# Cross-attention with an early mask branch, a reordered prologue and one query projection for both halves of the rows

### What does this kernel compute?

```python
B, T, S, DM, H, D, TOPK = 4, 256, 4096, 256, 16, 64, 32     # fp32; mask is B x S, all true in this case
def xattn(x, mem, mask, Wq, Wk, Wv, Wo, inv_temp):          # called with layernorm(x)
    q = heads(x @ Wq) * inv_temp                            # B, H, T, D
    k, v = heads(mem @ Wk), heads(mem @ Wv)                 # B, H, S, D
    scores = where(mask, q @ k.T / sqrt(D), -inf)
    full = softmax(scores)
    sparse = full * (scores >= top_k(scores, TOPK)[0][..., -1:])
    attn = sparse / (sum(sparse) + 1e-8)
    return (attn @ v).transpose().reshape(B, T, H * D) @ Wo
x = x + xattn(layernorm(x), ctx, ctx, mask, ...)
x = x + self_attention(layernorm(x), ...)
x = x + ffn(layernorm(x), ...)
```

### What was edited?

The mask counts are summed by a matmul with a column of ones, and DVE instead of POOL turns the sum into an integer. PE reads it and branches before the prologue, and the prologue is part of both copies. Its order is now a piece of keys, the two N, the queries of both halves, the second piece of keys. In the windows, X at `h` = 1 projects the 256 queries of the next pair at once, and ACT puts the second half aside; X at `h` = 0 has no projection, and ACT copies the half that was put aside to its place. SyncE no longer waits for X of `h` = 0 before it loads the next weights.

```diff
-PROLOGUE = [("N", 0, c) for c in range(2)] + [("Q", 0, 0), ("K", 1, 0), ("K", 1, 1)]
+PROLOGUE = [("K", 1, 0), ("N", 0, 0), ("N", 0, 1), ("Q", 0, 0), ("K", 1, 1)]
...
             if g + 1 < PAIRS:

                 sp.wait_ge(ring_full, at(g, ("K", 0, KVN - 1)) + 1)
-                sp.wait_ge(ring_free, at(g, ("X", 0, 0)) + 1)
                 load_weights((g + 1) % NB)
...
-        pool.wait_ge(missing_counted, 1)
-        pool.partition_all_reduce(missing_all[:], missing[:], RUNS, RMAX).then_inc(missing_step, 1)
-        pool.wait_ge(missing_step, 1)
-        pool.tensor_copy(missing_int[:, 0:1], missing_all[:]).then_inc(missing_ready, 1)
...
             .then_inc(missing_counted, 1)
+        dve.wait_ge(missing_summed, 1)
+        dve.tensor_copy(missing_int[:, 0:1], o_acc[0][0:1, 0:1]).then_inc(missing_ready, 1)
         dve.wait_ge(x_in, 16)
...
-        def take_q(half, src):
-            for head in range(2):
-                rows = slice(head * D, (head + 1) * D)
-                ins = act.activation(q_sb[rows, half, :], src[rows, :], ACT.Copy, scale=temps[rows, head:head + 1])
+        def take_q(src, second):
+
+            for half, dst in enumerate((q_sb[:, 0, :], second)):
+                for head in range(2):
+                    rows = slice(head * D, (head + 1) * D)
+                    ins = act.activation(dst[rows, :], src[rows, half * P:(half + 1) * P], ACT.Copy,
+                                         scale=temps[rows, head:head + 1])
...
-            if not isinstance(g, int) or g + h < PAIRS:
-                ins = take_q(1 - h, src[:, 256:256 + P])
+            if h and (not isinstance(g, int) or g + 1 < PAIRS):
+                ins = take_q(src[:, 256:256 + T], q_next[:])
+            if not h and (not isinstance(g, int) or 1 <= g < PAIRS):
+                ins = copy(q_sb[:, 1, :], q_next[:])
...
-        def project_q(g, half, dst):
-            row = (g // NB) * T + half * P
+        def project_q(g, dst):
+            row = (g // NB) * T
             for c in range(2):
                 last = pe.matmul(dst, wq_sb[:, c, :],
-                                 xnT[:, c, row:row + P] if isinstance(g, int) else xnT[:, c, bass.ds(row, P)],
+                                 xnT[:, c, row:row + T] if isinstance(g, int) else xnT[:, c, bass.ds(row, T)],
                                  start=(c == 0), stop=(c == 1))
...
+        def prologue():
+            for use in PROLOGUE:
+                kind, _, n = use
+                slot = slot_of(-1, use)
+                begin(-1, use)
+                if kind == "N":
+                    if n == 0:
+                        pe.wait_ge(ident_step, 3)
+                        pe.wait_ge(xn_ready, 1)
+                    turn_x(n, slot).then_inc(ring_full, 1)
+                elif kind == "Q":
+                    pe.wait_ge(ring_free, at(-1, ("N", 0, 1)) + 1)
+                    project_q(0, ring[slot][:, 0:T]).then_inc(ring_full, 1)
+                else:
+                    if n == 0:
+                        pe.wait_ge(weights_in, 48)
+                    need_context(0, n)
+                    project_k(n, slot).then_inc(ring_full, 1)
+            pe.wait_ge(ring_free, at(-1, ("Q", 0, 0)) + 1)
+            pe.wait_ge(pick_ready, 1)
+            pe.wait_ge(bias_ready, 1)
...
-            if not isinstance(g, int) or g + h < PAIRS:
-                if h:
-                    pe.wait_ge(weights_in, 48 * (g + 2))
-                ins = project_q(g + h, 1 - h, ring[slot][:, 256:256 + P])
+            if h and (not isinstance(g, int) or g + 1 < PAIRS):
+                pe.wait_ge(weights_in, 48 * (g + 2))
+                ins = project_q(g + 1, ring[slot][:, 256:256 + T])
...
         def all_pairs(with_mask):
+            prologue()
...
+        pe.wait_ge(ones_ready, 1)
+        pe.wait_ge(missing_counted, 1)
+        pe.matmul(o_acc[0][0:1, 0:1], ones[0:RUNS, :], missing[:], start=True, stop=True).then_inc(missing_summed, 1)
         pe.wait_ge(missing_ready, 1)
-        flag = pe.value_load(missing_int[0:1, 0:1], min_val=0, max_val=RUN)
+        flag = pe.value_load(missing_int[0:1, 0:1], min_val=0, max_val=B * S)
         with pe.If(flag):
             all_pairs(True)
```

More of the change, by code:

```diff
@@ L15 @@
 AX = mybir.AxisListType
-RMAX = bass.bass_isa.ReduceOp.max
 P = 128
@@ L81, in use_there @@
         return 0 <= g + h - 1 < PAIRS
-    return w <= UNIT_COUNT + 2
+    return 1 <= w <= UNIT_COUNT + 2
 def pair_uses():
@@ L153, in cross_attention @@
     q_sb = sb("q_x", [P, TT, P])
+    q_next = sb("q_next", [P, P])
     scores = sb("scores", [P, 2, 2, S])
@@ L182, in cross_attention @@
     missing = sb("missing", [RUNS, 1])
-    missing_all = sb("missing_all", [RUNS, 1])
-    missing_int = sb("missing_int", [RUNS, 2], I32)
+    missing_int = sb("missing_int", [1, 2], I32)
     spare = cand[:].rearrange("p a b n -> p (a b n)")
@@ L202, in cross_attention @@
     pick_ready, bias_ready, ones_ready = sem("pick_ready"), sem("bias_ready"), sem("ones_ready")
-    missing_counted, missing_step, missing_ready = sem("missing_counted"), sem("missing_step"), sem("missing_ready")
+    missing_counted, missing_summed, missing_ready = sem("missing_counted"), sem("missing_summed"), sem("missing_ready")
     ln_step, std_ready, xn_ready = sem("ln_step"), sem("std_ready"), sem("xn_ready")
@@ L490, in _ @@
             elif kind == "Q":
-                take_q(0, src[:, 0:P]).then_inc(ring_free, 1)
+                take_q(src[:, 0:T], q_sb[:, 1, :]).then_inc(ring_free, 1)
             else:
```

### What did one profiled run look like?

One profiled execution on the slowest core, in us unless ns is written; L12 is line 12 of the kernel. 1 busy time (PEld: TensorE's weight loads), 2 busy tenths in 40 slices (PEclk: granted clock), 3 DMA queues, 4 the chain that ended last, 5 costly groups with the idle time before them and its releaser, 6 DMA issues. The chain is left out here.

```text
span 2648.4 us, 69628 instructions
## 1 busy us (share of the span) xinstructions
PE 2536.4 (96%) x26068; PEld 1813.6 (68%) x26068; DVE 2067.3 (78%) x7770; ACT 2109.1 (80%) x3198; POOL 128.4 (5%) x276
## 2 busy tenths in 40 slices
PE   6999999999999999999999999999999999948887
PEld 3777777777777777777777777777777776735564
DVE  4877777888778787777778887777877777859777
ACT  4888888888888888888888888888888887826772
POOL 0000000000000000000000000000000000010000
PEclk9999999999999999999999999999999999967998
DMA  2000000020000000010000000100000000010000
GB/s 92 8 10 9 9 9 9 5 70 8 8 9 9 8 9 9 25 56 9 9 9 5 7 9 7 53 27 8 9 9 9 9 9 5 4 68 1 2 7 10
DMA packets 43889, 42.49 MB, mean 16 GB/s; under 512 B 24032, under 2 KB 38528, under 8 KB 43648
## 3 DMA queue, kind: packets, MB, share of 16 engines
q1 hardware_dynamic: 43648, 40.18, 4.9%
HBM read 39.12 MB, written 1.05 MB: 15 GB/s over the span
## 5 line engine op out<-in xcount | busy, mean ns | idle before, releaser
L360 DVE MAX8 cand<-scores 128x8 f32<-128x128 f32 x4096 | 825.5, 277 | 242.9 <-issue 242.8
L404 DVE SCALAR_TENSOR_TENSOR probs<-scores,top,probs 128x1024 f32<-128x1024 f32 x512 | 646.8, 1292 | 154.6 <-POOLq L307 154.6
L500 ACT ACTIVATE probs<-scores,neg_max 128x1024 f32<-128x1024 f32 x512 | 590.1, 1164 | 1.8 <-DVE neg_max L380 1.8
L476 ACT ACTIVATE scores<-ring 128x1024 f32<-128x1024 f32 x512 | 503.9, 1025 | 15.6 <-PE ring L635 7.4
L635 PE MATMUL ring<-keys,q_x 64*128 64x512 f32 x2048 | 510.0, 617 | 5.7 <-issue 5.7
L658 PE MATMUL o_acc<-pt,values 128*64 128x128 f32 x8192 | 506.5, 277 | 0.0
L476 ACT ACTIVATE pt<-ring 128x1024 f32<-128x1024 f32 x512 | 498.8, 1038 | 6.2 <-PE ring L650 6.2
L604 PE MATMUL ring<-wv_x,ctx_sb 128*128 128x128 f32 x4096 | 492.8, 279 | 0.1
L604 PEld LDWEIGHTS ring<-wv_x,ctx_sb 128*128 128x128 f32 x4096 | 468.5, 192 | 27.4 <-issue 26.4
L596 PE MATMUL ring<-ctx_sb,wk_x 128*128 128x512 f32 x1024 | 467.8, 600 | 0.0
L658 PEld LDWEIGHTS o_acc<-pt,values 128*64 128x64 f32 x8192 | 444.8, 137 | 17.3
(11 more groups left out here) (184 smaller groups left out, 1522.9 us busy)
## 6 DMA issues: line engine op xcount, KB each, us to landing
ctx_sb<-ctx_t SPq DMA_DIRECT2D x16, 1024.0 KB, 5.2
wq_x<-w_pack SPq DMA_DIRECT2D x32, 128.0 KB, 2.4
wk_x<-w_pack SPq DMA_DIRECT2D x32, 128.0 KB, 2.3
wv_x<-w_pack SPq DMA_DIRECT2D x32, 128.0 KB, 2.1
wo_x<-w_out SPq DMA_DIRECT2D x32, 128.0 KB, 2.0
x_sb<-x SPq DMA_DIRECT2D x1, 1024.0 KB, 5.6
out<-x_out SPq DMA_DIRECT2D x8, 128.0 KB, 1.7
gate_in<-w_gate SPq DMA_DIRECT2D x1, 768.0 KB, 6.6
```

Source lines behind the costliest of these rows:

```text
L360: last = dve.max(cand[:, h, head, 8 * k:8 * k + 8], scores[:, h, head, k * GRP:(k + 1) * GRP])
L404: dve.scalar_tensor_tensor(out=probs[:, head, chunk], in0=scores[:, par, head, chunk], scalar=top[:, par, head, TOPK - 1:TOPK], in1=probs[ ...
L476: return act.activation(dst, src, ACT.Copy)
L500: act.activation(probs[:, head, chunk], scores[:, par, head, chunk], ACT.Exp, bias=neg_max[:, par, head:head + 1], scale=float(D) ** -0.5, ...
```

### How fast was the old version?

| what | value |
|---|---|
| median of 3 runs | 2650.14 us (2649.21 to 2651.4) |
| the profiled execution's own time | 2650.19 us |
| its span | 2648.4 us |
| PE busy | 2536.4 us, 96% |
| PEld busy | 1813.6 us, 68% |
| DVE busy | 2067.3 us, 78% |
| ACT busy | 2109.1 us, 80% |
| POOL busy | 128.4 us, 5% |

### What did the forecast say?

PE was taken to bound the steady part, while at the start it waits. About 9 us from the start and 10 from the windows, 19 gained, gave 2632 us, range 2624 to 2642; faster by over 0.2% with chance 0.87.

### What happened to the run time?

Change in run time: -0.58%.

The change takes 2634.38 us (median of 5 runs, 2632.18 to 2638.93), the kernel before 2650.14 (5 runs, 2649.21 to 2651.95). The ratio is 0.9942 with a 95% interval of 0.993 to 0.9955: 0.6% faster, 15.8 us. The profiled execution took 2634.38 us, its span is 2632.8, against 2648.4 before. PE was busy for 2528.2 us (2536.4 before), DVE for 2075.7 (2067.3), ACT for 2108.9 (2109.1), POOL for 127.2 (128.4). The busy times hardly show the gain; the order of events does.

The account below looks back on a forecast made before the run.

Parts of the forecast that it names:

- The branch would be over at 13 us: At the start: PE's branch, 4.60 us before, moves to about 8.5 us while rows and context load, over at 13.
- a smaller miss: At the start: the branch takes longer while the context load fills the DMA engines, returning most of the 9 us.
- The keys ahead of the rows would fill PE's wait, 3.5 us: In the prologue: first keys, 3.5 us, go before the rows' turning, which moves from 14 to about 16.5 us.
- The low clock's 2.9 us behind the first score would go: Behind the first score: without the pause, eight score and eight key records lose the low clock's 2.9 us.
- The start in all: Start of the kernel: first score near 26 us instead of 31.97, plus the low clock's 2.9; together about 9 us.
- The windows, 0.33 us for each pair: Steady part: one wide projection, about 0.95 us, replaces two narrow ones, 1.28 us; 10 us over 31 pairs.
- No wait from ACT's longer work on X: Windows: ACT gets one small copy per pair, has a fifth of its time free, so no wait was expected.
- the strongest way to a slower kernel: Windows: ACT's longer X stalls PE 0.7 us, the copy 0.3, per pair; 32 us lost, 2663 us; slower overall 0.05.

### Why the prediction came out as it did

The time forecast, 2632 us, was 2.4 us too low, in the right direction and for the right two reasons: an earlier start, and a cheaper projection of queries in the windows. (A window is the work on one half of the rows; two make a pair, the loop's round. X is the use of a PSUM buffer in each window that holds a small count product, a projection of queries and the output projection.) Inside, several steps were off, and some of them cancel. Of the 19 us forecast 12.8 came from these two reasons; the other 2.8 of the 15.6 us of span were not forecast, so that the time came so near is in part luck.

**The main cause.** Two causes of about the same size make the gain: an earlier start, 5.45 us net, and a cheaper projection in the windows, 7.4. For the start, PE's flag and branch were moved ahead of the prologue, and the flag was made early enough to do so. Before, PE sat idle for 5.66 us ahead of the first score at 31.97 us, 4.60 of them after ACT had copied out the last keys (27.37), and then ran at half pace: the granted clock was 0.50 from 31 to 37 us, the lower of its two levels. Afterwards the first score comes at 28.06 us, 3.91 earlier, and the stretch behind it saves 3.24 more. That is 7.15 of the 15.6 us of span, of which the next windows gave 1.70 back. It takes both parts. With the branch first but the counts left to POOL, the flag came at 16.78 us instead of 7.79 and the first score at 34.78, in the fastest execution of nine; their median was 2647.07 us (0.9978 of the kernel before, against the change's 0.9942). The windows bring the other part: 0.225 us for a pair, 6.5 us in 29 pairs. With the wide projection alone, 29 pairs gained 6.3 us while the start was no better than before.

**The branch would be over at 13 us.** Missed by 2.1: PE's first keys stood at 15.13 us. I had taken the branch of before, 4.60 us, as its price anywhere, and that one ran while the DMA engines were nearly quiet. A marker matmul put right behind the branch ran 7.03 us after the flag; with the loads of the context and of two weights held back it ran 4.29 us after the flag. I had named this as a smaller miss that would return most of 9 us. The branch took 2.7 us longer; what of that reaches the end was not measured, since holding the load back delays the first keys. A section of the Trainium skill bears on it, "Runtime: NRT & Kernel Launch", "Instruction fetch mechanics": a taken branch to code outside the pages that the engine holds makes it wait for a DMA fetch of that code. The traces agree: one instruction packet travels inside each of these branches.

**The keys ahead of the rows would fill PE's wait, 3.5 us.** The reason was wrong, the sum came out nearly right. PE had no wait left to fill, since the branch ended (15.13 us) after the rows were ready (14.45). With the rows turned first again, the first score came at 27.60 us instead of 28.06, and the time, 2638.11 us or 0.9946 of the kernel before, can't be told from the change's. Whatever came first behind the pause ran at half pace: the keys held PE for 5.27 us instead of 3.5, the rows' turning behind them for 1.91 instead of 3.5. I had read the 3.5 us of turning from a trace where it was itself the slow work.

**The low clock's 2.9 us behind the first score would go.** Right: scores and keys there took 2.8 us less (1.80 and 0.99), and the first window's projection, which has gone, 0.5.

**The start in all.** Forecast 9 us, measured 7.15 at the first count product (53.47 us instead of 60.62). The next windows took 1.70 back, which I had no term for. PE idles for 3.21 us ahead of that product in both kernels and runs at the lower clock afterwards, a granted clock of 0.50 in the change from 53 to 59 us and in the kernel before only from 62 to 65. The wide projection falls into that stretch: it held PE for 1.87 us, the narrow one for 0.55. Most of the 1.70 is how long the low clock lasted in this one execution: with just the marker added the same stretch took 0.43 us back, with the context's load held back as well 0.15, and with the old order of the prologue 1.58. So the start was worth 5.45 us at the next count in the change, 5.2 with the marker, 6.0 with the old order, and 6.9 with the narrow projections kept.

**The windows, 0.33 us for each pair.** The mechanism held and the size was off: 0.225. The two narrow projections cost 1.28 us as read. The wide one was estimated at 0.95 us from the keys' pace and took 1.06. That is 6.5 us in 29 pairs, 0.2 in the next, and 0.64 in the last, where the narrow projection has gone and no wide one stands: 7.4 us where 10 were forecast.

**No wait from ACT's longer work on X.** Right. ACT was in X of the second window from 1046.74 to about 1049.2 us, with 0.74 us for the second half, while PE's groups followed each other without a gap. A stall of PE there, 0.7 us for each pair, was what I had held the strongest way to a slower kernel; it didn't happen.

**What wasn't forecast.** The rest is 0.6 us of shorter pause at the end of the loop, 1.32 us between the last pair's second count and the last output projection and 0.8 in the later layers. The last two have no cause in the traces that I found. The later layers are the same in all these kernels, and from the last output projection to the end they took 321.8 us in the change, 322.6 before, 328.0 with the marker and 329.7 with the context's load held back. With the marker that projection stood at 2311.29 us, 0.3 later than in the change, yet the span was 2639.3 against 2632.8. So a difference of some us between two whole times can come from layers that no edit touched, and terms of 1 us can't be assigned from one trace.

### What carries over to other kernels?

A branch on a value cost PE 4.3 to 7.5 us in these traces, ahead of its work as well as in the middle of it. Put it where the engine has no work yet, and ask first when the value is ready, since an early branch on a late flag gained nothing at the first score. Its price was higher while bulk loads ran (7.03 against 4.29 us), so read it from a stretch with the same DMA traffic. A duration read right behind an idle stretch may belong to the stretch and not to the operation: when the order changed here, the slow pace stayed in its place and fell on whatever came first. And lay the starts of the same instructions in two traces side by side up to the end of the part that was changed, since the untouched layers behind it differed by up to 8 us.

### What did the runs show of the hardware?

- PE's first matmuls ran at half pace while the granted clock's record read 1.00. In the change eight 512-column key records began about 0.85 us apart until 18.7 us and 0.43 apart afterwards, with a granted clock of 1.00 in every microsecond from 14 to 21. Behind later pauses the record does show 0.50.
- How long the first half pace lasted changed from one trace to another. The same key group, begun at 15.1 to 15.4 us, held PE for 5.27 us in the change, 5.57 with the narrow projections kept and 6.57 with the marker. "TensorE: Matmul & The Clock Gate" of the Trainium skill, under "What's actually happening", says that the number of slow matmuls at a kernel's start is "run-variable"; the three groups agree.
- POOL's reduction across partitions began only at 16.33, 16.15 and 16.10 us in the three traces that have it, some 9 us after its input was ready, though it takes 0.38 us.
- Two kernels that differ only in the queries' projections, with the copies and waits that go with them, differ about where PE leaves the loop: with the narrow ones it has no pause there, with the wide ones 2.48 us and half pace behind it. The cause was not found. Of the eight traces that one alone has no pause; in the others it is 2.2 to 3.1 us.
